# Gates worked out in two halves of the nodes, and mixing begun three expert slots sooner

## What was changed

The gates are worked out for tiles 0 to 49 and for tiles 50 to 97 by themselves, each half after its two folded parts are taken. The steps of the two halves are shared out among eight positions (3, 4, 3, 3, 1, 2, 1, 1 steps) instead of seven. ScalarE takes a square root and an exponential for each half. Mixing runs from slot 172, at the same 7/4 groups a slot; the five late groups are the same. After slot 195, two groups remain.

```diff
-VALUES = (2, 2, 2, 1, 2, 1, 1)
+VALUES = (3, 4, 3, 3, 1, 2, 1, 1)
...
-SQRT_AT = (SUMS_AT + 3) // 2
-TOP_AT = (SUMS_AT + 5) // 2
-GATES_BY = (SUMS_AT + 6) // 2
-MIX_FROM = GATES_BY + 1
-LATE = -(-MIX_FROM // EXPERTS)
+SQRT_AT = ((SUMS_AT + 1) // 2, (SUMS_AT + 4) // 2)
+TOP_AT = ((SUMS_AT + 2) // 2, (SUMS_AT + 6) // 2)
+MIX_FROM = (SUMS_AT + 3) // 2
+GATES_BY = (SUMS_AT + 7) // 2
+LATE = -(-(GATES_BY + 1) // EXPERTS)
+SCORED = (slice(0, 50), slice(50, TILES))
...
                 if n == GATES_BY:
-                    sp.wait_ge(top_ready, 1)
+                    sp.wait_ge(top_ready, 2)
...
-                if n == SQRT_AT:
-                    act.wait_ge(var_ready, 1)
-                    act.activation(mu, var, ACT.Sqrt, bias=eps[:, :]).then_inc(std_made, 1)
-                if n == TOP_AT:
-                    act.wait_ge(top_ready, 1)
-                    act.activation(gates, scores, ACT.Exp).then_inc(top_done, 1)
+                for i, part in enumerate(SCORED):
+                    if n == SQRT_AT[i]:
+                        act.wait_ge(var_ready, i + 1)
+                        act.activation(mu[:, part], var[:, part], ACT.Sqrt, bias=eps[:, :]).then_inc(std_made, 1)
+                    if n == TOP_AT[i]:
+                        act.wait_ge(top_ready, i + 1)
+                        act.activation(gates[:, part], scores[:, part], ACT.Exp).then_inc(top_done, 1)
...
+            def take_sums(i):
+
+                n = 25 if i < 3 else TILES - 75
+                dve.wait_ge(sums_ready, i + 1)
+                bank = (psA, psB)[i % 2]
+                dve.tensor_copy(sums[:, 25 * i:25 * i + n, :].rearrange("p t c -> p (t c)"),
+                                ps[:, bank:bank + n * CH]).then_inc(sums_taken, 1)
+
+            def gates_of(i):
+
+                part = SCORED[i]
+                n = part.stop - part.start
+                sums_, agg_, squares_, den_, scores_, gates_, beaten_ = (
+                    v[:, part, :] for v in (sums, agg, squares, den, scores, gates, beaten))
+                mu_, var_ = mu[:, part], var[:, part]
...
+                dve.wait_ge(sums_taken, 2 * i + 2)
+                link(dve.tensor_scalar(den_, sums_[:, :, HE:HE + 4], 1e-16, None, ALU.add))
...
+                dve.tensor_scalar(var_, var_, 1.0 / HE, None, ALU.mult).then_inc(var_ready, 1)
+                yield
+                dve.wait_ge(std_made, i + 1)
...
+                dve.tensor_tensor(scores_, scores_, per_tile(EXPERTS), ALU.subtract).then_inc(top_ready, 1)
+                link(dve.tensor_scalar(beaten_, beaten_, 1.5, None, ALU.is_lt))
+                yield
+                dve.wait_ge(top_done, i + 1)
...
             def gate_values():
 
-                for i in range(4):
...
+                first, second = gates_of(0), gates_of(1)
+                for i in range(2):
+                    take_sums(i)
                     yield
...
+                for k in range(7):
+                    next(first)
+                    yield
+                    if k == 2:
+                        for i in range(2, 4):
+                            take_sums(i)
+                            yield
+                for _ in second:
+                    yield
```

More of the change, by code:

```diff
@@ L1424, in _ @@
             flags_read.pass_by()
-            def per_score(v):
-                return v.rearrange("p (o n) -> p o n", o=1).broadcast_to([P, TILES, HE])
-            def gate_values():
-                for i in range(4):
[L1432 to L1440, removed]
+            def take_sums(i):
[4 more added lines that the diff above has]
+                                ps[:, bank:bank + n * CH]).then_inc(sums_taken, 1)
@@ new lines, in gates_of, with per_score, per_tile @@
+            def gates_of(i):
[4 more added lines that the diff above has]
+                mu_, var_ = mu[:, part], var[:, part]
+                def per_score(v):
+                    return v.rearrange("p (o n) -> p o n", o=1).broadcast_to([P, n, HE])
+                def per_tile(width):
+                    return mu_.rearrange("p (t o) -> p t o", o=1).broadcast_to([P, n, width])
+                dve.wait_ge(sums_taken, 2 * i + 2)
+                link(dve.tensor_scalar(den_, sums_[:, :, HE:HE + 4], 1e-16, None, ALU.add))
+                link(dve.reciprocal(den_, den_))
@@ L1441, in gate_values @@
                 for hd in range(HEADS):
-                    link(dve.tensor_tensor(agg[:, :, hd * 4:hd * 4 + 4], sums[:, :, hd * 4:hd * 4 + 4],
-                                           den[:, :, hd:hd + 1].broadcast_to([P, TILES, 4]), ALU.mult))
+                    link(dve.tensor_tensor(agg_[:, :, hd * 4:hd * 4 + 4], sums_[:, :, hd * 4:hd * 4 + 4],
+                                           den_[:, :, hd:hd + 1].broadcast_to([P, n, 4]), ALU.mult))
                 yield
                 dve.wait_ge(gates_need, 48)
-                link(dve.tensor_tensor(agg, agg, per_score(gat_bias), ALU.add))
@@ L1447, in gate_values @@
[L1447 to L1450, removed]
+                link(dve.tensor_tensor(agg_, agg_, per_score(gat_bias), ALU.add))
+                link(dve.tensor_reduce(mu_, agg_, AX.X, ALU.add))
+                link(dve.tensor_scalar(mu_, mu_, 1.0 / HE, None, ALU.mult))
@@ L1451, in gate_values @@
+                link(dve.tensor_tensor(agg_, agg_, per_tile(HE), ALU.subtract))
                 yield
-                link(dve.tensor_tensor(squares, agg, agg, ALU.mult))
-                link(dve.tensor_reduce(var, squares, AX.X, ALU.add))
-                dve.tensor_scalar(var, var, 1.0 / HE, None, ALU.mult).then_inc(var_ready, 1)
+                link(dve.tensor_tensor(squares_, agg_, agg_, ALU.mult))
+                link(dve.tensor_reduce(var_, squares_, AX.X, ALU.add))
+                dve.tensor_scalar(var_, var_, 1.0 / HE, None, ALU.mult).then_inc(var_ready, 1)
@@ L1455, in gate_values @@
                 yield
[L1456 to L1460, removed]
-                yield
-                link(dve.tensor_reduce(scores, agg.rearrange("p t (h e) -> p t e h", e=EXPERTS), AX.X, ALU.add))
-                link(dve.tensor_scalar(scores, scores, 1.0 / HEADS, None, ALU.mult))
@@ new lines, in gates_of @@
+                link(dve.reciprocal(mu_, mu_))
+                link(dve.tensor_tensor(agg_, agg_, per_tile(HE), ALU.mult))
+                link(dve.tensor_tensor(agg_, agg_, per_score(gamma), ALU.mult))
+                link(dve.tensor_tensor(agg_, agg_, per_score(beta), ALU.add))
+                yield
+                link(dve.tensor_reduce(scores_, agg_.rearrange("p t (h e) -> p t e h", e=EXPERTS), AX.X, ALU.add))
+                link(dve.tensor_scalar(scores_, scores_, 1.0 / HEADS, None, ALU.mult))
@@ new lines, in gates_of @@
+                link(dve.memset(beaten_, 0.0))
+                for k in range(EXPERTS):
+                    for j in range(k + 1, EXPERTS):
+                        link(dve.tensor_tensor(var_, scores_[:, :, k], scores_[:, :, j], ALU.is_ge))
+                        link(dve.tensor_tensor(beaten_[:, :, j], beaten_[:, :, j], var_, ALU.add))
+                        link(dve.tensor_scalar(var_, var_, -1.0, 1.0, ALU.mult, ALU.add))
+                        link(dve.tensor_tensor(beaten_[:, :, k], beaten_[:, :, k], var_, ALU.add))
+                    if k == 0:
@@ L1472, in gate_values @@
                         yield
[L1473 to L1476, removed]
+                link(dve.tensor_reduce(mu_, scores_, AX.X, ALU.max))
+                dve.tensor_tensor(scores_, scores_, per_tile(EXPERTS), ALU.subtract).then_inc(top_ready, 1)
@@ L1477, in gate_values @@
+                link(dve.tensor_scalar(beaten_, beaten_, 1.5, None, ALU.is_lt))
                 yield
[L1478 to L1482, removed]
-                yield
+                dve.wait_ge(top_done, i + 1)
+                link(dve.tensor_tensor(beaten_, beaten_, gates_, ALU.mult))
@@ new lines, in gates_of, with gate_values @@
+                link(dve.tensor_reduce(mu_, beaten_, AX.X, ALU.add))
+                link(dve.reciprocal(mu_, mu_))
+                link(dve.tensor_tensor(gates_, beaten_, per_tile(EXPERTS), ALU.mult))
+                yield
+            def gate_values():
+                first, second = gates_of(0), gates_of(1)
[11 more added lines that the diff above has]
+                    yield
```

## The computation

```python
agg = segment_sum(msg, dst, M).reshape(M, HEADS * NUM_EXPERTS) + b_gat
scores = _layernorm(agg, ln_gamma, ln_beta).reshape(M, HEADS, NUM_EXPERTS).mean(1)
topk_s, topk_i = jax.lax.top_k(scores, TOP_K)           # 2 of 4
w = jax.nn.softmax(topk_s, axis=-1)
for ei in range(NUM_EXPERTS):
    g = jnp.where(topk_i == ei, w, 0.0).sum(-1)
    hh = jax.nn.gelu(x @ W1[ei] + b1[ei], approximate=False)
    out = out + g[..., None] * (hh @ W2[ei] + b2[ei])
```

## Baseline

| what | value |
|---|---|
| time, median of 3 runs | 5061.69 us (5059.23 to 5062.51) |
| span of the profiled execution | 6911.7 us |
| TensorE (PE) busy, share of the span | 3753.1 us, 54% |
| VectorE (DVE) busy | 3168.5 us, 46% |
| ScalarE (ACT) busy | 2519.0 us, 36% |
| GpSimd (POOL) busy | 2930.0 us, 42% |
| chain that ended last: PE, DVE | 37%, 22% |

### Profiler output for the unedited kernel

One profiled execution on the slowest core, in us unless ns is written; L12 is line 12 of the kernel. 1 busy time (PEld: TensorE's weight loads), 2 busy tenths in 40 slices (PEclk: granted clock), 3 DMA queues, 4 the chain that ended last, 5 costly groups with the idle time before them and its releaser, 6 DMA issues.

```text
span 6911.7 us, 57628 instructions
## 1 busy us (share of the span) xinstructions
PE 3753.1 (54%) x13909; PEld 2554.0 (37%) x13909; DVE 3168.5 (46%) x7238; ACT 2519.0 (36%) x6769; POOL 2930.0 (42%) x3037
## 2 busy tenths in 40 slices
PE   1433555555555555555557225555555545548987
PEld 1222222233323233223236114344444434436765
DVE  8887455555555555444446001223333222224557
ACT  1211444444444455444454002233233322224521
POOL 0002656566556576656531763333333444440001
PEclk9766677767666677666675557777777777778988
DMA  3113333333333333333336111111111111111138
GB/s 110 57 37 76 83 81 84 81 83 83 80 81 83 81 89 89 87 80 87 84 84 230 13 13 29 24 27 27 27 39 29 24 24 26 23 24 35 39 117 304
DMA packets 270277, 478.83 MB, mean 69 GB/s; under 512 B 78347, under 2 KB 174038, under 8 KB 264332
## 3 DMA queue, kind: packets, MB, share of 16 engines
q0 software_dynamic: 128928, 271.00, 16.5%
q1 hardware_dynamic: 141036, 204.30, 8.7%
HBM read 363.43 MB, written 111.63 MB: 69 GB/s over the span
## 4 chain that ended last, share of the span: by engine, by line
PE 37%; DVE 22%; issue 16%; another core or an unknown queue 15%; ACT 5%; DVEq 4%; POOL 0%; DMA 0%; SPq 0%; ACTq 0%; POOLq 0%
PE ps L1663 14%; PE ps L1717 8%; PE ps L1730 8%; DVE MEM L1244 4%; DVEq L1231 3%; ACT hot L739 2%; DVE MEM L908 2%; DVE MEM L910 2%; ACT hot L718 2%; DVE MEM L1421 2%; PE ps L1693 1%; DVE MEM L921 1%; DVE MEM L922 1%; PE ps L1781 1%
## 5 line engine op out<-in xcount | busy, mean ns | idle before, releaser
L627 POOL DMA_INDIRECT MEM<-h_table,MEM x1856 | 1805.7, 973 | 1733.9 <-DVE MEM L1024 605.5
L1663 PE MATMUL ps<-MEM,hot 128*128 128x257 f32 x3712 | 1497.0, 528 | 732.6 <-ACT hot L739 380.4
L640 POOL DMA_INDIRECT MEM<-gate_table,FI x1122 | 1083.1, 965 | 1589.8 <-DVE MEM L1403 1037.8
L1244 DVE SCALAR_TENSOR_TENSOR MEM<-MEM,FI,ps 128x257 f32 x1856 | 895.3, 482 | 1312.6 <-PE ps L1663 583.5
L1663 PEld LDWEIGHTS ps<-MEM,hot 128*128 128x128 f32 x3712 | 799.8, 248 | 1368.5 <-ACT hot L739 748.1
L718 ACT ACTIVATE hot<-iota_row,FI 128x128 f32<-128x128 f32 x1856 | 735.1, 396 | 887.6 <-PE ps L1663 422.3
L1730 PE MATMUL ps<-MEM 128*128 128x256 f32 x3136 | 811.8, 409 | 216.1 <-issue 199.1
L1717 PE MATMUL ps<-MEM 128*128 128x256 f32 x3136 | 810.8, 410 | 212.3 <-issue 189.8
L739 ACT ACTIVATE hot<-hot,FI 128x128 f32<-128x128 f32 x1856 | 889.0, 479 | 2.2
L1421 DVE TENSOR_TENSOR MEM<-MEM,ps 60x128 f32 x1122 | 314.2, 280 | 1064.8 <-remote 535.6
L1717 PEld LDWEIGHTS ps<-MEM 128*128 128x128 f32 x3136 | 631.0, 205 | 335.4 <-issue 219.8
(11 more groups left out here) (288 smaller groups left out, 3260.9 us busy)
## 6 DMA issues: line engine op xcount, KB each, us to landing
y_rows<-MEM SPq DMA_DIRECT2D x176, 256.0 KB
MEM<-y_rows SPq DMA_DIRECT2D x44, 1024.0 KB, 6.0
MEM<-h_table,MEM POOLq DMA_INDIRECT x1856
h_table<-MEM SPq DMA_DIRECT2D x196, 128.5 KB, 2.7
MEM<-gate_table,FI POOLq DMA_INDIRECT x1122
x_rows<-MEM SPq DMA_DIRECT2D x14, 896.0 KB, 6.7
xT_tiles<-MEM SPq DMA_DIRECT2D x14, 896.0 KB, 4.3
MEM<-xT_tiles SPq DMA_DIRECT2D x98, 128.0 KB
```

The source lines that it names most:

```text
L627: pool.indirect_dma_start(rings[c % 2][:, j, :], None, h_table, bass.IndirectOffsetOnAxis(ap=GI.bitcast(I32)[:, q:q + 1], axis=0)).then_in ...
L640: pool.indirect_dma_start(GR[:, c % GATE_RING, j, :], None, gate_table, bass.IndirectOffsetOnAxis(ap=FI.bitcast(I32)[:, q:q + 1], axis=0)) ...
L1244: dve.scalar_tensor_tensor(target, target, falls[:, p, j:j + 1], ps[:, at:at + ROW], ALU.mult, ALU.add).then_inc(added, 1)
L1663: pe.matmul(ps[:, at:at + ROW], hot[:, q % HOTS, :], rings[p][:, j, :], start=True, stop=True).then_inc(summed, 1)
```

## A guess before measuring

VectorE was taken to bound the gates, TensorE the mixing stretch, and VectorE alone the tail. The tail's 19.5 us less 3 us at the gates gave about 16 us off: 5046 us, 8 times in 10 between 5038 and 5060.

## Timing with the edit

New time over old: 0.9972, so close to no change.

The changed kernel takes 5047.42 us (median of 5 runs) against 5060.77 us (median of 5): 13.35 us less, a ratio of 0.9972 with a 95% interval of 0.9962 to 0.9983.

The account below looks back on a forecast made before the run.

Parts of the forecast that it names:

- the loss at the gates: Around the gates: TensorE was estimated to enter the mixing stretch 3 us later.
- Six groups move out of the tail, 6 x 3.25 = 19.5 us: After the last matmul: six of eight groups move into the slots, at 3.25 us each, saving 19.5 us.
- VectorE's 35 idle microseconds in the late slots say that they can take the groups: In the mixing stretch: VectorE idles 35 us, so the slots can take the six groups from the tail.
- Halving adds fixed costs of about 8 us, and as much work moves under the folds: At the gates: halved arrays add about 8 us; about as much first-half work moves under the second pair of folds.
- The gates end no earlier, and TensorE enters the late slots 3 us later: At the gates: five groups between them and three gelu waits instead of two make TensorE enter mixing 3 us later.
- The way to a slower kernel, loads crowding the DMA engines: Late slots: loads crowd DMA engines at 0.89, stretching slots 30 us or more, ending near 5075 us; slower given 0.11.
- The sum: Whole kernel: 19.5 us off the tail minus 3 us at the gates, about 16 us off.

## Afterwards

### Why the prediction was right

The forecast was 5046 us in a range of 5038 to 5060, and 5047.42 us was measured, 13.35 us less than before. The direction and the mechanism held. Of the two terms of the sum, the tail was sized 3.7 us too large; the loss at the gates, forecast at 3 us, came out between 1.9 and 4.8 us by different readings. Three stages are spoken of: the gates' stage from the first folding matmul to the hidden-layer matmuls of slot 178, the late slots from there to the last late group's weighting, and the tail behind it.

**The main cause: five groups of mixing no longer stand behind TensorE's last matmul.** After that matmul VectorE worked alone for 28.59 us (72 instructions, nine groups of stored outputs) and now for 12.76 us (32 instructions, four groups), 15.83 us less, with the store and the end behind it the same. Putting the old tail back, with all else at the gates as changed, gave 5063.93 us, 4.81 us above the kernel before in the same set of runs. Shortening the tail alone, by mixing two groups a slot with the gates in one piece, gave 5043.81 us, 15.31 us under it.

**"Six groups move out of the tail, 6 x 3.25 = 19.5 us": mis-sized.** It was five groups and 15.83 us. The chain of waits showed one piece of 64 instructions, and that was read as the whole tail. The schedule says more: the last slot mixes its own groups (one before, two after) behind the last matmul as well, so the count is nine against four, not eight against two. And a group in an unbroken row takes 28.59 / 9 = 3.18 us, not the 3.25 us of one that stands alone.

**"VectorE's 35 idle microseconds in the late slots say that they can take the groups": true, but not where this change put them.** The late slots mix one group fewer than before (VectorE 123.58 us against 126.76); the gates' stage holds seven groups in place of one. That the late slots have the room was shown by two groups a slot with the gates in one piece: VectorE worked 139.41 us in them and they took 162.19 us, as long as before.

**"Halving adds fixed costs of about 8 us, and as much work moves under the folds": right.** With the halves alone, mixing as before, VectorE works 7.5 us more in the gates' stage than before (52.15 against 44.67 us, with one mixed group in each). A comparison over 98 elements takes about 334 ns and one over 50 still about 247 (the kernel before, then the changed one):

```profile
L1468 DVE TENSOR_TENSOR MEM<-MEM 128x98 f32<-128x98 f32 x6 | 2.0, 334 | 0.2
```

```profile
L1481 DVE TENSOR_TENSOR MEM<-MEM 128x50 f32<-128x50 f32 (+1 forms) x12 | 3.0, 247 | 0.4
```

Under the folds VectorE's work rose from about 3 to 11.32 us in the changed kernel. The Trainium skill, "VectorE: DVE Perf Modes", in the section on the TRN2 errata, says that an operation reading SBUF pays a fixed extra latency per instruction and not a constant factor; the trace agrees in that half the elements still cost 247 of 334 ns.

**"The gates end no earlier, and TensorE enters the late slots 3 us later": the sign right, the size not shown to be wrong.** The stage from the first fold to the late slots went from 101.63 to 103.50 us, 1.87 us longer. But the same gates in one piece took 100.05 us in another trace (that of two groups a slot), 3.45 us less than the changed kernel's; and the changed gates with the old tail put back were timed 4.81 us above the kernel before, with an interval from 0 to 9.6 us.

The 3 us were a net of two parts that the forecast did not have. The last gates are written 89.1 us after the first fold, where it was 79.5 us: three groups, 9.68 us of VectorE, are mixed ahead of the second half's last comparisons. (The forecast spoke of five groups between the gates; the other two come behind the last gates.) TensorE's last wait on a gelu so ends 10.23 us later, 89.98 us after the first fold in place of 79.75. But from there to the late slots it needs 13.52 us in place of 21.88, 8.36 us less: 6.9 us because the last exponential stands one slot later in ScalarE's program and one slot's matmuls have gone ahead of it, 1.5 us because the 16 matmuls behind the wait ran faster (5.17 us against 6.69). 10.23 - 8.36 = 1.87 us. With the halves kept but no group between them, the gates were written after 79.3 us and the stage took 95.33 us, 6.3 us less than before; the groups mixed between the halves took back 8.2 us. So the split is a gain at the gates though it makes the last gates known no sooner. Whether the later exponential alone would give that gain was not tested.

**The way to a slower kernel, loads crowding the DMA engines: it did not come.** The late slots take 162.19 us at a DMA share of 0.88, against 162.27 us at 0.89. Even at two groups a slot, 356 GB/s and a share of 0.95, they take 162.19 us: TensorE sets their length (158.99 us busy).

**The sum.** Forecast: 19.5 - 3, about 16 us. By the traces: 15.83 - 1.87 = 14.0 us. Timed: 13.35 us. The tail was sized 3.7 us too large, and that covers the whole difference. By these traces the loss at the gates was 1.1 us too large as well, which would cancel a part of it; but two traces of the same gates are 1.6 us apart, so that is not shown.

The case is thus not one of gates known sooner. For the time of the whole change the split's use was to open three more slots for mixing, and those slots' worth could have been had by mixing a little faster in the slots that were there, with VectorE at 126.76 of 162.27 us. The two together, halves with no group between them and then two groups a slot, were not run.

### What to carry to other kernels

When the chain ends with one engine alone, count from the schedule and the timeline all that stands behind the last instruction of the engine that bounded the stage before, not the one merged piece that the chain shows. If that work can be spread over slots which another engine sets, first see whether the slots already in use have room: here the pace of two groups a slot in place of 7/4, a change of one expression, gave as much as the split. And filling an engine early is not free where its next result is waited for: three groups put before the second half's last comparisons made the stage 8.2 us longer, while four more groups in the late slots left them at 162.19 us.

### What the runs showed of the hardware that was not expected

- A wait of TensorE was mostly followed by a lower granted clock, and the longest wait not by the lowest. The stage table cut to the 16 or 17 matmuls behind each wait, first of the changed kernel (waits of 3.43, 4.09 and 9.72 us) and then of the halves alone (4.83, 2.35 and 6.09 us); PEclk is the third figure from the end:

```profile
4816.69:4823.20 6.51, 6.51 (x16) 5.25 (x17) 6.20 (x12) 1.25 (x1) 0.00 (x0) 0.53 1.03 407
4830.94:4837.19 6.25, 6.25 (x16) 5.07 (x17) 5.63 (x17) 1.25 (x1) 0.00 (x0) 0.56 0.54 201
4850.53:4855.60 5.07, 5.07 (x17) 4.27 (x18) 5.07 (x14) 1.41 (x4) 0.73 (x1) 0.71 0.90 287
```

```profile
4814.80:4819.93 5.13, 5.13 (x17) 4.27 (x17) 4.85 (x9) 1.25 (x1) 0.00 (x0) 0.69 1.03 400
4825.90:4829.46 3.56, 3.56 (x17) 3.15 (x18) 3.28 (x7) 1.25 (x1) 0.00 (x0) 1.00 0.02 5
4839.17:4845.75 6.58, 6.58 (x17) 5.28 (x18) 0.00 (x0) 1.40 (x4) 0.00 (x0) 0.53 0.60 185
```

  The same work takes 6.51 us at a granted clock of 0.53, most of it at the lower level of 1.2 GHz, and 3.56 us at 1.00, the level of 2.4 GHz. What that costs depends on which wait it follows. Behind an earlier one it was taken off the next wait: in two traces of the changed gates TensorE was busy for 86.26 and 83.25 us and waited for 17.24 and 20.26 us, and the stage took 103.50 and 103.51 us. Only behind the last wait was it on the path.
- A change of ScalarE's function costs 1.28 us here and nothing else that the trace shows, as at the last exponential of the changed kernel: it starts at 4847.23 us and takes 0.36 us, the load begins at 4847.61, and the gelu starts at 4848.90, 0.01 us after its end. The Trainium skill, "ScalarE: Activation LUTs", in the section on what ACT_TABLE_LOAD costs, gives about 1283 ns for the load and a drain of about 1380 ns with it for every switch; the load agrees, the drain is not seen here.
- The DMA engines went from 322 to 356 GB/s in the late slots, at a share of 0.95 in place of 0.89, when two groups a slot were mixed, and the late slots did not grow: 162.19 us against 162.27.
